# Three tiles to a weight block, a contiguous low-rank copy, and two output tiles spread over the last head

### What is the reference?

```python
def lora_linear(x, W, b, Bm, Am):              # rank 16, SCALING 0.5
    out = einsum('bld,od->blo', x, W) + b
    upd = einsum('blr,or->blo', einsum('bld,rd->blr', x, Bm), Am)
    return out + SCALING * upd

def attn(x):                                   # 16 heads of 128
    q, k, v = (split(lora_linear(x, W, b, B, A)) for each of q, k, v)
    p = softmax(einsum('bhqd,bhkd->bhqk', q, k) * 128 ** -0.5)
    return lora_linear(merge(einsum('bhqk,bhkd->bhqd', p, v)), Wo, bo, Bo, Ao)

def ffn(x):
    a = sign(layernorm(x) * gamma + beta)
    s = sign(weight - mean(weight, axis=1))
    return (einsum('bsi,oi->bso', a, s) + bias) * alpha

xn = layernorm(x)
x = x + attn(xn) + ffn(xn)
```

### Which lines change?

AT is written in the order in which the transposes leave it, and the permutation is made by GpSimd's copy of each block's 128 columns. In the FFN stage the four steps of a weight block lie in two tiles of three instead of two of two, and the transposing store and the next load follow every third tile. In the last chunk of each head the projection is taken four matmuls a group in the first half and two in the second, its evictions come earlier, and norm and spread move up by a group. In the last head, from chunk 3 on, the output projection of tiles 0 and 1 is taken in pieces between the groups, in the two projection banks, and DVE adds it to the residual in eight pieces. The output stage starts at tile 2, and the last softmax sum stands behind its first half tile.

```diff
...
     fst_st = [place(f"fws{i}", 40, F32, 4) for i in range(3)]
+    at_at = pos[0]
     AT = place("AT", D, BF16, 2)
...
     oc = [place("oc0", NCH * 512, BF16, 2, at=k0_at)]
-    rr = [place("rr0", D, F32, 4, at=k0_at + 16384)]
+    rr = [place("rr0", D, F32, 4, at=k0_at + 16384), place("rr1", D, F32, 4, at=at_at)]
     pos[0] = r_at
     oc += [place(f"oc{i}", NCH * 512, BF16, 2) for i in (1, 2)]
-    rr += [place(f"rr{i}", D, F32, 4) for i in (1, 2, 3, 4)]
+    rr += [place(f"rr{i}", D, F32, 4) for i in (2, 3, 4)]
     assert pos[0] <= cst_at
...
         return b, sum((c % 3 if c < NQC else c % 2) == b for c in range(C + 1))
+
+    def w_steps(t):
+
+        j, r = divmod(t - 1, 3)
+        return [4 * j + 2 * r, 4 * j + 2 * r + 1] if 0 <= j < 6 and r < 2 else []
+
+    def share(qc, g):
+
+        if qc == NQC - 1:
+            return (4 * g, 4 * g + 4) if g < 8 else (16 + 2 * g, 18 + 2 * g)
+        return 3 * g, 3 * g + 3
...
-                if t in (3, 5, 7, 9, 11, 13):
-                    turn_w((t - 3) // 2)
-                    load_w((t - 1) // 2)
+                if t in (3, 6, 9, 12, 15, 18):
+                    turn_w(t // 3 - 1)
+                    load_w(t // 3)
                 if t in (24, 25):
...
                                 w_target(j).ap().rearrange("p (c n) -> p c n", n=128)).then_inc(S("st_wo"), 16)
-                    if h == H - 1 and qc == 3:
+                    if h == H - 1 and qc == 2:
...
                                      s_o.ap().rearrange("(c p) t -> p c t", p=128)[:, :, 0:512]).then_inc(S("ld_oc0"), 16)
-                        sp.dma_start(rr[0].ap(), s_r.ap()[0:128, :]).then_inc(S("ld_rr0"), 16)
+                        for t in range(2):
+                            sp.dma_start(rr[t].ap(), s_r.ap()[t * 128:(t + 1) * 128, :]).then_inc(S(f"ld_rr{t}"), 16)
             P = LAST
...
             sp.wait_ge(S("tree"), LAST + 1)
-            for t in range(1, 4):
+            for t in range(2, 4):
                 sp.dma_start(rr[t].ap(), s_r.ap()[t * 128:(t + 1) * 128, :]).then_inc(S(f"ld_rr{t}"), 16)
...
                     if c >= 3:
-                        sp.wait_ge(S("om"), 2 * 4 * (c - 2))
+                        sp.wait_ge(S("om"), 2 * (4 * (c - 2) - 2))
                     sp.dma_start(oc[c % 3].ap().rearrange("p (c n) -> p c n", n=512),
...
                     pool.wait_ge(S("mcm"), mcn["w", 4 * before[-1] + 3] + 1)
-                pool.tensor_copy(AP[m][32 * m:32 * m + R, :], AT[32 * m:32 * m + R, row * 128:(row + 1) * 128]).then_inc(
-                    S("ap"), 1)
+
+                pool.tensor_copy(AP[m][32 * m:32 * m + R, :].rearrange("r (i c) -> r c i", c=16),
+                                 AT[32 * m:32 * m + R, :].rearrange("r (c p) -> r c p", p=128)[
+                                     :, :, 8 * row:8 * row + 8]).then_inc(S("ap"), 1)
...
             for t in range(NT):
-                if t in (4, 6, 8, 10):
+                if t in (4, 7, 10, 13):
                     pool.wait_ge(S("ub"), t)
-                    factor(t // 2 + 1)
+                    factor((t - 1) // 3 + 2)
                 pool.wait_ge(S("u"), t + 1)
...
                     transposes_x(t + 1)
-                if 1 <= t <= 12:
-                    e = 2 * (t - 1)
-                    w_step(e, pj[0], mcn["w", e] - 1)
+                ws = w_steps(t)
+                if ws:
+                    w_step(ws[0], pj[0], mcn["w", ws[0]] - 1)
                 ffn(t, 1, 0)
...
                     transposes_a(t + 1)
-                if 1 <= t <= 12:
-                    e = 2 * (t - 1) + 1
-                    w_step(e, pj[1], mcn["w", e] - 1)
+                if ws:
+                    w_step(ws[1], pj[1], mcn["w", ws[1]] - 1)
                 ffn(t, 1, 1)
...
+            def output_early(u):
+
+                for i in range(128 * u // 80, 128 * (u + 1) // 80):
+                    n, ic = divmod(i, 16)
+                    t, og = divmod(n, 4)
+                    if i == 0:
+                        pe.wait_ge(S("ld_wo"), 16)
+                        pe.wait_ge(S("ld_oc0"), 16)
+                        pe.wait_ge(S("pje"), 3 * H * NQC)
+                    if ic == 0 and n >= 2:
+                        pe.wait_ge(S("oe1"), n - 1)
+                    ins = pe.matmul(pj[n % 2].ap(), oc[0][:, ic * 512 + t * 128:ic * 512 + t * 128 + 128],
+                                    woT[:, ic * D + og * 512:ic * D + og * 512 + 512],
+                                    start=(ic == 0), stop=(ic == NCH - 1), skip_group_check=True)
+                    if ic == 15:
+                        ins.then_inc(S("om1"), 1)
+
             def weight_sum(QC):
...
                         if C < H * NQC:
-                            project(C, 3 * g, 3 * g + 3)
+                            project(C, *share(qc, g))
+                        elif h == H - 1 and qc >= 3:
+                            output_early((qc - 3) * 16 + g)
                         if g >= 1:
...
                             w_step(ws[1], mc, mcn["w", ws[1]])
-                        if g == 13 and C < H * NQC and C % 2:
+                        if g == (12 if qc == 7 else 13) and C < H * NQC and C % 2:
                             norm(C // 2)
-                        if g == 15 and qc == 7 and h + 1 < H:
+                        if g == 14 and qc == 7 and h + 1 < H:
                             spread(h + 1)
-            weight_sum(LAST)
-
...
             pe.wait_ge(S("exd"), 128 * H)
-            for t in range(NT):
+            for t in range(2, NT):
                 c = t // 4
...
                 for hf in range(2):
-                    F = 2 * t + hf
+                    F = 2 * (t - 2) + hf
                     if F >= 2:
...
                     ins.then_inc(S("om"), 1)
+                    if F == 0:
+                        weight_sum(LAST)
...
                 dve.wait_ge(S("at_mm"), m + 1)
-                dve.tensor_scalar(AT[32 * m:32 * m + R, :].rearrange("r (p c) -> r c p", c=16),
-                                  psA[m % 2].ap().bitcast(BF16)[0:R, :].rearrange("r (c p) -> r c p", p=128),
+                dve.tensor_scalar(AT[32 * m:32 * m + R, :], psA[m % 2].ap().bitcast(BF16)[0:R, :],
                                   LORA_SCALING, None, ALU.mult).then_inc(S("at_ev"), 1)
...
                     evict_x(t + 1)
-                if 1 <= t <= 12:
-                    w_evict(2 * (t - 1), pj[0])
+                ws = w_steps(t)
+                if ws:
+                    w_evict(ws[0], pj[0])
                 ffn_out(t, 0)
-                if 1 <= t <= 12:
-                    w_evict(2 * (t - 1) + 1, pj[1])
+                if ws:
+                    w_evict(ws[1], pj[1])
             ffn_out(NT - 1, 1)
...
+            def early_out(n):
+                t, og = divmod(n, 4)
+                cols = slice(og * 512, (og + 1) * 512)
+                dve.wait_ge(S("om1"), n + 1)
+                if og == 0:
+                    dve.wait_ge(S("rc"), t + 1)
+                dve.tensor_tensor(rr[t][:, cols], pj[n % 2].ap(), rr[t][:, cols], ALU.add).then_inc(S("oe1"), 1)
+
             for h in range(H):
...
                     ws = w_events(h, qc)
+                    last = h == H - 1
+                    if last and qc == 5:
+                        early_out(2)
                     if QC > 0:
...
                         tree_half(2 * QC - 1, 1)
+                    if last and qc == 6:
+                        early_out(4)
                     if QC > 0:
...
                         finish(QC - 1)
+                    if last and qc in (4, 7):
+                        early_out(1 if qc == 4 else 6)
                     tree_half(2 * QC, 0)
...
                             bound(h + 1)
+                    if last and qc in (3, 5, 6):
+                        early_out({3: 0, 5: 3, 6: 5}[qc])
             tree_half(2 * LAST + 1, 0)
...
             tree_join(LAST)
+            early_out(7)
             finish(LAST)
-            for t in range(NT):
+            for t in range(2, NT):
                 for hf in range(2):
-                    F = 2 * t + hf
+                    F = 2 * (t - 2) + hf
                     half = slice(hf * 1024, (hf + 1) * 1024)
...
                             evict_p(3 * (C - 1) + 2)
-                        if g == 6 and C < H * NQC:
+                        if g == (4 if qc == 7 else 6) and C < H * NQC:
                             evict_p(3 * C)
-                        if g == 11 and C < H * NQC:
+                        if g == (8 if qc == 7 else 11) and C < H * NQC:
                             evict_p(3 * C + 1)
...
             for t in range(NT):
-                act.wait_ge(S("oe"), 2 * t + 2)
+                if t < 2:
+                    act.wait_ge(S("oe1"), 4 * t + 4)
+                else:
+                    act.wait_ge(S("oe"), 2 * (t - 2) + 2)
                 act.dma_start(out_d.ap()[t * 128:(t + 1) * 128, :], rr[t % 5].ap()).then_inc(S(f"st_out{t % 5}"), 16)
```

### What did one profiled run look like?

One profiled execution on the slowest core, in us unless ns is written; L12 is line 12 of the kernel. 1 busy time (PEld: TensorE's weight loads), 2 busy tenths in 40 slices (PEclk: granted clock), 3 DMA queues, 4 the chain that ended last, 5 costly groups with the idle time before them and its releaser, 6 DMA issues.

```text
span 4430.6 us, 61370 instructions; the slowest of 8 cores (4425.2 to 4430.6 us)
## 1 busy us (share of the span) xinstructions
PE 4227.3 (95%) x20448; PEld 1927.8 (44%) x20448; DVE 2440.3 (55%) x2326; ACT 2838.7 (64%) x2930; POOL 902.7 (20%) x441
## 2 busy tenths in 40 slices
PE   2788999899999999999999999999999999999999
PEld 1444554344444444444444444444444444324444
DVE  7555651365565665655655656656556656671111
ACT  3544552677777777777777777777777777880000
POOL 0444552121111111111111111111111111004331
PEclk7799999999999999999999999999999999999999
DMA  5455454444444444444344344444434434316552
GB/s 171 162 164 179 167 204 158 143 127 139 127 121 135 120 125 143 121 128 126 118 140 126 120 135 120 125 143 120 134 120 124 145 115 124 116 50 224 190 190 114
DMA packets 382072, 615.36 MB, mean 139 GB/s; under 512 B 250512, under 2 KB 283792, under 8 KB 354448
## 3 DMA queue, kind: packets, MB, share of 16 engines
q1 hardware_dynamic: 370976, 577.86, 41.4%
q10 hardware_dynamic: 10800, 33.58, 2.0%
HBM read 451.99 MB, written 109.05 MB: 127 GB/s over the span
## 4 chain that ended last, share of the span: by engine, by line
PE 91%; ACT 3%; DVE 2%; issue 2%; DMA 1%; SPq 1%; ACTq 1%; POOL 0%; DVEq 0%; POOLq 0%
PE pj L634 30%; PE psA L675 19%; PE avb L693 19%; PE psA L747 10%; PE psA L596 9%; ACT pT L1124 2%; PE mc L584 1%; DVE fws L797 1%; PE mc L703 1%; SPq L278 1%; ACTq L981 0%; PE mc L645 0%; PE avb L557 0%; PE mc L560 0%; PE avb L567 0%
## 5 line engine op out<-in xcount | busy, mean ns | idle before, releaser
L1124 ACT ACTIVATE pT<-psA,negc 128x1024 bf16<-128x1024 f32 x2048 | 2256.5, 1116 | 607.7 <-PE psA L675 602.6
L634 PE MATMUL pj<-xc,WT 128*128 128x512 bf16 x6144 | 1643.1, 380 | 0.4 <-DMA WT<-wbf 0.4
L675 PE MATMUL psA<-qT,kT 128*128 128x512 bf16 x4096 | 1220.9, 380 | 42.8 <-ACT pT L1124 42.6
L693 PE MATMUL avb<-pT,vh 128*128 128x512 bf16 x4096 | 1200.7, 380 | 0.4 <-ACT pT L1124 0.4
L634 PEld LDWEIGHTS pj<-xc,WT 128*128 128x128 bf16 x6144 | 601.3, 98 | 727.7 <-issue 5.3
L931 DVE RECIPROCAL rec<-mc 128x512 f32<-128x512 f32 x128 | 429.8, 3358 | 486.7 <-PE mc L703 486.7
L912 DVE TENSOR_TENSOR tre<-pT 128x4096 bf16<-128x4096 bf16 x256 | 585.7, 2288 | 148.6 <-ACT pT L1124 148.6
L675 PEld LDWEIGHTS psA<-qT,kT 128*128 128x128 bf16 x4096 | 387.3, 98 | 550.5 <-issue 120.0
L693 PEld LDWEIGHTS avb<-pT,vh 128*128 128x128 bf16 x4096 | 399.8, 98 | 489.0 <-issue 11.2
L482 POOL TENSOR_TENSOR sq<-qT 128x512 bf16<-128x512 bf16 x128 | 132.9, 1039 | 1855.2 <-ACT qT L1087 1855.2
L596 PE MATMUL psA<-swT,aT 128*128 128x512 fp8e4 x2048 | 464.6, 385 | 42.5 <-DVE xr L849 39.3
(11 more groups left out here) (92 smaller groups left out, 2070.5 us busy)
## 6 DMA issues: line engine op xcount, KB each, us to landing
xc<-s_xn SPq DMA_DIRECT2D x128, 2048.0 KB, 9.3
xr<-x SPq DMA_DIRECT2D x32, 1024.0 KB, 5.8
s_r<-xr SPq DMA_DIRECT2D x32, 1024.0 KB, 4.3
rr<-s_r SPq DMA_DIRECT2D x32, 1024.0 KB, 4.9
out<-rr ACTq DMA_DIRECT2D x32, 1024.0 KB, 3.9
wst<-wq SPq DMA_DIRECT2D x16, 1024.0 KB, 7.6
s_xn<-xnT SPq DMA_DIRECT2D x32, 512.0 KB, 5.1
wst<-wk SPq DMA_DIRECT2D x16, 1024.0 KB, 7.1
```

The costliest lines, as they stand in the source:

```text
L634: ins = pe.matmul(pj[G % 2].ap(), WT[p][h % 2][:, ic * 128:(ic + 1) * 128], xv[:, :, ic, :], start=(ic == 0), stop=(ic == NCH - 1), skip_g ...
L675: ins = pe.matmul(psA[U % 2][:, j * 512:(j + 1) * 512], kT[h % 2][:, kt * 128:(kt + 1) * 128], qT[h % 2][:, qc * 512:(qc + 1) * 512], star ...
L693: ins = pe.matmul(avb.ap(), vh[h % 2][:, kt * 128:(kt + 1) * 128], pT[HF % 3][:, (kt % 16) * 512:(kt % 16 + 1) * 512], start=(kt == 0), st ...
L1124: act.activation(pT[HF % 3][:, (U % 8) * 1024:(U % 8 + 1) * 1024], psA[U % 2].ap(), AF.Exp, bias=negc[h % 2][:, 2:3]).then_inc(S("exd"), 1)
```

### What were the times without the change?

| what | value |
|---|---|
| time, median of 3 runs | 4462.35 us (4460.4 to 4462.77) |
| the profiled execution's own time | 4432.12 us |
| its span, slowest core | 4430.6 us |
| TensorE matmul busy | 4227.3 us (95%) |
| ScalarE busy | 2838.7 us (64%) |
| DVE busy | 2440.3 us (55%) |
| GpSimd busy | 902.7 us (20%) |
| chain that ended last, share of TensorE | 91% |

### Faster or slower?

Change in run time: -2.9%.

The changed kernel takes 4333.5 and 4334.5 us in its two quickest runs, all cores at granted clocks of 0.989 to 0.992; the ratio to the three runs of the kernel before is 0.9714, with a 95% interval of 0.9685 to 0.9742. With all its cores at 0.980 to 0.986 the kernel before takes 4432 to 4439 us, so the change itself is worth 98 to 105 us, 2.2 to 2.4%, and not the 128 us between 4462 and 4334.

A forecast was written before the change was run, and what follows sets the result against it. TensorE was taken to bound nearly the whole span; start 20, FFN stage 37, head boundaries 15 and output 16 sum to 88 us saved, giving 4375 us, range 4350 to 4410.

The forecast's parts named there:

- The start: Start stage: DVE's four low-rank factor copies shrink from 8.73 to 1.5-2.5 us; weight loads limit next; 20 us counted of about 26.
- The FFN stage: FFN stage: five waits of the FFN matmul on DVE, 39.3 us, mostly go with three tiles to a block; 37 us.
- The head boundaries: Attention: scores wait 42.6 us for ScalarE, about 30 at boundaries and in the last head; earlier norm and spread return 15.
- The output: Last head and output: two tiles leave the end, 27.6 us, and a 6.1 us wait is covered; net about 16 us.
- The feared loss: Last head and tail: DVE's additions delay trees, loads starve the tail, 30 us or more each; 4475 us, slower chance 0.02.

### Why the prediction missed, though most of its mechanisms held

The forecast was 4375 us, 88 us below the earlier median of 4462.35, and the kernel takes 4334 us. The main cause of the gain is that TensorE waits less for DVE in the start (19.5 instead of 51.9 us) and not at all in the FFN stage (39.3 us before): of the 97.7 us by which the profiled span fell, 31.0 lie in the start and 48.0 in the FFN stage, and each of the two came out at the same size (31.0 and 48.2 us) when its part of the change was made alone. Of the rest, 11.0 us lie in attention and 7.7 in the last head and output. With the contiguous copy alone or the three tiles alone the time behind the FFN stage stayed at 3730.3 and 3730.4 us (3730.1 before), so the 18.7 us belong to the edits in attention and output.

**The step that failed most: what the gain was subtracted from.** The forecast took 88 us from the measured 4462.35 us and passed over the profiled execution's own 4432.12 us. In later comparisons the kernel before took 4434.5, 4434.8 and 4439.2 us with all cores at granted clocks of 0.980 to 0.986, 4456.3 us with two cores at 0.979 and 0.974, and 4471.3 us with one die at about 0.971. So some 28 us of the base most likely came with a lower clock and were not work, and no part of the change could be held to account for them; this is inferred and not shown, since the runs at 4462 us left no record by core. Taken from 4432 to 4435 us, the same 88 us give 4344 to 4347 us, 10 to 13 us above the measured time instead of 41. The remaining 10 us are the terms of the sum: start and FFN stage were put 22 us too low, head boundaries and output 12 us too high.

**The start: right mechanism, sized at 20 instead of 31 us.** The forecast expected the loads of the FFN weight to become the limit soon after DVE's four scattered copies shrank. With the contiguous copy alone (and GpSimd making the permutation) the stage went from 145.3 to 114.3 us, and DMA moved 222 GB/s in it instead of 175. Each copy went from 8.73 to 1.22 us, 4 x 7.51 = 30.0 us, and all of it came out: DVE's stream set the stage, and the loads followed.

**The FFN stage: right mechanism, sized at 37 instead of 48 us.** The five waits for DVE, which itself stood behind a load of projection weights issued within the same tile, did go, as forecast. What was left out is the clock: the granted clock was 1.00 ahead of such a wait and averaged 0.77 in the stretch after it, where 32 matmuls took 9.07 us while 16 had taken 3.62 before. TensorE's idle time in the stage fell from 40.4 to 1.5 us and its busy time, for the same matmuls, from 514.8 to 505.7 us: 38.9 + 9.1 = 48.0. With three tiles to a block alone, the stage took 507.0 us, so none of this came from the other parts.

**The head boundaries: sized at 15, measured 11.** The forecast expected the earlier norm and spread (the matmuls that prepare the next head's bound for the exponentials) to remove waits of the scores for ScalarE. Between heads these waits did vanish, from 25.6 us to 0.4. But the norm, moved up a group, now waits for DVE's eviction of a weight block, 11.2 us in 14 waits. With the norm put back at its old group the spread waited for DVE's maximum instead, 11.1 us in 14 waits, and the time stayed at 4334.3 us. So the earlier norm brought nothing; whether the earlier spread or the new rhythm of the projections and their evictions took the scores' waits away, no run separates.

**The output: sized at 16, measured 7.7.** The forecast moved two output tiles into the last head and the last softmax sum behind output matmuls. Most terms held: the output stage lost two tiles (27.6 us) and gained a wait of 4.7 us for the residual of tile 2 (forecast 4); the chunks with early output take 19.6 to 20.0 us (forecast 19.5) instead of about 17; the 6.1 us wait for the last softmax sum went. What the forecast missed is a wait of 7.1 us for the first attention chunk, which was asked for only one chunk ahead. Loading it a chunk earlier took that wait away but brought only 3.3 us, since GpSimd's residual additions then fell on DVE's tree, 6.61 us for an addition of 2.29, and the softmax sum came 3.9 us late. With the early output undone the kernel took 4337.4 us, 3 to 4 us more, and even these are not certain: that kernel kept the two early residual additions on GpSimd, and one addition of DVE's tree beside them took 6.61 us, so that TensorE waited 4.7 us in it for a softmax sum.

**The feared loss**, of DVE's early additions holding back the last head and of loads starving the output stage, did not come. From chunk 4 of the last head on TensorE is busy without a gap (19.60 of 19.60 us), so the additions hold nothing back there; the two loads that came late cost 7.1 and 4.7 us.

### What carries over to other kernels?

Before a gain is subtracted from a measured time, hold the profiled execution's own time and clocks beside that time; where they differ by more than the runs scatter, forecast from the undisturbed one. A wait that TensorE lost was worth here the wait plus the slower matmuls behind it (38.9 and 9.1 us in the FFN stage), and both can be read from the stage's idle and busy time. Work moved into an engine's idle slots must be sized against what the slots really hold: 27.6 us moved brought some 3.6 us, perhaps less, because the five chunks grew by about 14 us and two operands came late, by 7.1 and 4.7 us.

### What did the runs show of the hardware?

A DVE addition of two bf16 tiles in SBUF took 6.61 us instead of 2.29 while GpSimd worked on 128x2048 f32 additions, in two kernels; it ended 2.2 us after GpSimd did, as if it had stood still until then. The Trainium skill says in "SBUF — State Buffer", section "SBUF: two separate sides", that a DVE operation with two SBUF inputs and a GpSimd operation that reads SBUF contend for a shared port pair, and that the one that starts first holds it for the whole instruction while the other is blocked. The 4.3 us more, close to one GpSimd addition (4.5 us), agree with it.

The four bf16 copies of 16x2048 from PSUM that wrote with a step of 16 elements (32 bytes) cost 8.73 us each on DVE, 7.2 times the contiguous ones, while GpSimd's scattered copies of 16x128 rose only from 1.04 to 1.48 us.
